# Moving the attention mask from TensorE to VectorE, one compare for five one-hots, and an earlier weighing product

## The chip, the cores and the metric

The kernel runs on one core of a Trainium2 chip. Its metric is the device time of one execution in microseconds (us): the median of three executions is 6540.24 us (6534.82 to 6548.97). The engines named below are TensorE (PE in the rows; PEld is its loading of weights), VectorE (DVE), ScalarE (ACT), GpSimd (POOL, which here issues gathers) and SyncE (SP, which issues stores).

## The reference, cut to what matters

Two graph layers over 6250 nodes with 256 features and 200,000 edges, each followed by a residual and a layer norm. The change lies in the second layer:

```python
transformed = einsum('ni,rio->rno', x, W) + b[:, None, :]     # 6 relations
agg = zeros((6, 6250, 256)).at[edge_types, dst].add(transformed[edge_types, src])
s = transpose(agg, (1, 0, 2))                                 # 6 rows for each node
q, k, v = split(s @ in_proj_w.T + in_proj_b, 3)               # 4 heads of 64
scores = einsum('nrhd,nshd->nhrs', q, k) / sqrt(64)           # 6 x 6 for each node and head
probs = softmax(scores, axis=-1)
attn = einsum('nhrs,nshd->nrhd', probs, v)
out = ((attn @ attn_out_w.T + attn_out_b).mean(axis=1) + x) @ proj_w.T + proj_b
```

A row of scores joins only the six relation rows of the same node.

## The kernel before, in words

The first three stages sort the edges into chunks (`prepare_phase`), compute the first layer (`attend_phase`, `update_phase`) and write the relation rows of all nodes to HBM. The last stage, `relate_mix_phase`, takes some 2900 us of the 6551 us and is all that the change touches, but for the type of one table that `prepare_phase` writes.

A visit is one group of 21 nodes with their 6 relation rows: 126 rows. There are 25 units of 12 visits, 300 visits in all. The stage runs two pipelines side by side. The first sums edges. GpSimd gathers 128 rows of 256 features for each chunk (L1892, a ring of 32 chunks), VectorE makes a one-hot matrix of 128 edges by 126 target rows for each chunk (L2278), TensorE multiplies the two (`sums`, L1937, three PSUM banks in turn), and VectorE adds each product to a running sum that is kept or restarted by a flag (`add_sum`, L2288). The flags come from the table `keep`; ScalarE copies five at a time (L2203) once the rows of those chunks have landed. SyncE stores finished sums to HBM. There are 25 chunks for 4 visits, that is 6.25 for each, and this pipeline runs 20 turns ahead of the second one: at the start of the stage 20 turns do sums alone, at the end 20 visits have no sums.

The second pipeline is the attention of a visit v. TensorE computes the scores of its 4 heads into two PSUM banks: first an identity product writes the mask (0 within a node, a huge negative number elsewhere) into each bank (L1960), then the heads' products are added to it (L1968). VectorE takes the row maxima from PSUM (`maxima`, L2307, two reduces) and scales them (`over`, L2315). ScalarE takes the exponentials of the four heads from PSUM with the row sums (`exps`, L2104). VectorE makes the reciprocals of the sums and a weight matrix from them (`shares`, L2321 and L2325, in the next visit). TensorE weighs (`weigh`, L1995), ScalarE copies (L2125, `copy_shares`), TensorE turns the result (`turn_shares`, L2002), ScalarE copies again (L2131, `copy_gt`), TensorE multiplies with the visit's summed rows (`gather`, L2013) and ScalarE copies the result into `ut` (L2138, `copy_u`). The last four steps share one PSUM bank, `p_m`.

The order of the work is written out by hand: every engine runs its own list in order, and the engines meet by semaphores alone. In turn v TensorE does: mask and scores of v; two sums; the weighing of v-2; in three of twelve turns the output products of the unit before; queries and keys (L1950) for a later visit; two more sums; in half of the turns transposes; the turning of the shares of v-2; the other sums; `gather` of v-3. VectorE does: maxima and `over` of v, `shares` of v-1, then the additions of the turn's sums, with five one-hots after each fifth sum. ScalarE does: the flag copies, DMA issues in some turns, the exponentials of v, then the copies of v-2 and v-3 in the order above.

```python
def scores(v, i, x):
    if past(v, 1):
        eng.wait_ge(pr_done, v)          # the exponentials of v-1 have been read
```
```python
def weigh(v, x):
    eng.wait_ge(gd_done, v + 1)
    if past(v, 2):
        eng.wait_ge(u_done, v - 1)       # the bank p_m has been read by copy_u(v-2)
```

Of the kernel before, what the change touches and what calls it, by code (L numbers as in the profile page):

```python
# [5 lines left out]
ALU = mybir.AluOpType  # L6
ACT = mybir.ActivationFunctionType
# [7 lines left out]
P = 128  # L15
# [83 lines left out]
def past(i, n):  # L99

    return not isinstance(i, int) or i >= n


def prepare_phase(nc, a, t):


    with ExitStack() as ctx:
# [3 lines left out]
        keep = s.sb("keep", [P, G1 * P])  # L111
# [1540 lines left out]
def relate_mix_phase(nc, a, out, t):  # L1652


    with ExitStack() as ctx:
# [11 lines left out]
        keep = s.sb("keep", [P, G1 * P])  # L1667
# [23 lines left out]
        mask = s.sb("mask", [WR, 2 * WR], BF16)  # L1691
# [56 lines left out]
        sc_ps = s.sem("sc_ps")  # L1748
        top_done = s.sem("top_done")
# [62 lines left out]
        with nc.Block() as block:  # L1812
# [88 lines left out]
            def _(eng):  # L1901
# [13 lines left out]
                eng.wait_ge(mask_step, 4)  # L1915
# [38 lines left out]
                def scores(v, i, x):  # L1954

                    if past(v, 1):
                        eng.wait_ge(pr_done, v)
                    for e in range(2):

                        eng.matmul(p_sc[e][0:WR, 0:2 * WR], t.ident_b[0:WR, 0:WR], mask[:, :],  # L1960
                                   start=True, stop=False)
                    if x % 4 == 0:
                        eng.wait_ge(qk_done, i * 12 + x + 4)
                    at = slice(WR * x, WR * x + WR)
                    for b in range(2):
                        for e in range(2):
                            rows = slice(HD * e, HD * e + HD)
                            mm = eng.matmul(p_sc[e][0:WR, WR * b:WR * b + WR], qk[rows, b, at],  # L1968
                                            qk[rows, 2 + b, at], start=False, stop=(b == 1))
                            if b == 1:  # L1970
                                mm.then_inc(sc_ps, 1)
# [77 lines left out]
                def turn(k, r, i, x):  # L2049
# [12 lines left out]
                    scores(v, i, x)  # L2062
                    for c, q in todo[0:2]:
                        sums(k, c, q)
                    if past(v, WEIGH):
                        weigh(v - WEIGH, (x - WEIGH) % SBW)
# [28 lines left out]
            def _(eng):  # L2095
                act = nc.scalar.activation

                def exps(v, x):
# [4 lines left out]
                    for h in range(H):  # L2103
                        ins = act(pr[x % 4][:, h, :], p_sc[h % 2][0:WR, WR * (h // 2):WR * (h // 2) + WR], ACT.Exp,  # L2104
                                  bias=ntop[x % 2][:, h:h + 1], scale=HD ** -0.5,
                                  accum_out=den[x % 4][:, h:h + 1])
# [141 lines left out]
                eng.wait_ge(mask_step, 4)  # L2248
# [11 lines left out]
            def _(eng):  # L2260
# [12 lines left out]
                def one_hots(k, g):  # L2273

                    if g % 5 == 0:
                        eng.wait_ge(rw_set, k * 3 + g // 5 + 1)
                    for q in range(5 * g, 5 * g + 5):
                        ins = v_.tensor_scalar(oh[:, q % OR, :], t.iota[:, 0:WR], rw[:, q % IR:q % IR + 1], None,  # L2278
                                               ALU.is_equal)
                    ins.then_inc(hot, 1)  # L2280
# [21 lines left out]
                def maxima(v, x):  # L2302
                    eng.wait_ge(sc_ps, v * 2 + 2)
                    if past(v, 2):
                        eng.wait_ge(ntop_done, v - 1)
                    for e in range(2):
                        v_.tensor_reduce(top[x % 2][:, e:H:2],  # L2307
                                         p_sc[e][0:WR, 0:2 * WR].rearrange("p (b m) -> p b m", b=2),
                                         AXX, ALU.max).then_inc(top_done, 1)

                def over(v, x):
                    eng.wait_ge(top_done, v * 2 + 2)
# [98 lines left out]
                eng.wait_ge(mask_step, 2)  # L2411
                for h in range(2):
                    v_.tensor_copy(mask[:, WR * h:WR * h + WR], same[:, :]).then_inc(mask_step, 1)
# [18 lines left out]
def resnorm_gnn(nc, a, out):  # L2432
    with ExitStack() as ctx:
# [3 lines left out]
                  for n in ("src", "dst", "edge_type_6", "edge_type_64")}  # L2437
# [5 lines left out]
                     for k, (dt, width) in enumerate(((I32, G2 * P), (F32, G1 * P), (F32, G1 * P), (U16, G1 * P),  # L2443
# [64 lines left out]
```

## Time and profile before

| what | value |
|---|---|
| median of three executions | 6540.24 us |
| the profiled execution | 6552.83 us |
| its span in the trace | 6551.1 us, 135674 instructions |
| PE busy over the span | 5206.5 us, 79% |
| DVE busy | 4026.0 us, 61% |
| ACT busy | 2472.2 us, 38% |
| POOL busy | 3452.1 us, 53% |
| mean granted clock of TensorE | 0.91 |

Busy is the time in which the engine has an instruction of the program running; register, semaphore and DMA-issuing instructions don't count. The chain that ended last is followed back from the last instruction, at each step to what released it or to the instruction in front of it on its engine; "issue" in it is time in which the engine waited for nothing that the profile shows, and "another core or an unknown queue" (in other views "remote") is a wait whose releaser the profile can't name. Ends of matmuls are modelled.

### The profile page before, as it was taken

Reading aid. Unit: us, or ns where it says so; the run is one execution under the profiler, and the core shown is the slowest. Engines: PE = TensorE matmul, PEld = TensorE weight load, DVE = VectorE, ACT = ScalarE, POOL = GpSimd, SP = SyncE. Lnnn points to the kernel's source line nnn. Section 1 sums busy time; section 2 is a strip of 40 time slices with the busy share of each in tenths; the row PEclk is TensorE's granted clock in tenths of the full one; section 3 lists DMA queues with packets and bytes.
Section 4 is the critical chain, followed back from the end, with each engine's and each line's share of the span. In section 5 each row is a group of like instructions: output and inputs, shape, how many; then the busy total and the mean of one; then the engine's idle time right before and its main releaser. Section 6 shows DMA issues by size and latency. Waiting matters only on the chain. (4 is left out here: it accounts for less than half of the span.)

```text
span 6551.1 us, 135674 instructions
## 1 busy us (share of the span) xinstructions
PE 5206.5 (79%) x35890; PEld 3584.2 (55%) x35891; DVE 4026.0 (61%) x12083; ACT 2472.2 (38%) x9191; POOL 3452.1 (53%) x3692
## 2 busy tenths in 40 slices
PE   5557777777777777777789578888888888888887
PEld 3346555555556656556645245555555555555554
DVE  4546666666666666666677456666666666666662
ACT  3334444444444444444422023333333433333334
POOL 3345555555555555555534565555555555555540
PEclk8878998899988898998989789999999999999998
DMA  4466666666666666666556444444444434444431
GB/s 140 136 198 185 188 188 188 186 188 188 189 186 189 190 189 189 188 192 183 164 176 219 131 135 123 128 118 132 121 128 123 129 117 123 122 125 119 124 109 31
DMA packets 530351, 1012.11 MB, mean 154 GB/s; under 512 B 78656, under 2 KB 315796, under 8 KB 530050
## 3 DMA queue, kind: packets, MB, share of 16 engines
q0 software_dynamic: 222064, 682.28, 36.4%
q1 hardware_dynamic: 182776, 177.93, 8.6%
q10 hardware_dynamic: 125274, 149.65, 7.6%
q14 instruction: 200, 1.64, 0.1%
q8 instruction: 37, 0.61, 0.0%
HBM read 877.62 MB, written 135.15 MB: 155 GB/s over the span
## 5 line engine op out<-in xcount | busy, mean ns | idle before, releaser
L932 POOL DMA_INDIRECT at_kv<-kv_rows,at_idx x1760 | 1675.3, 952 | 1257.3 <-remote 511.3
L1892 POOL DMA_INDIRECT rm_xg<-tx_rows,rm_src x1568 | 1490.4, 951 | 1180.6 <-PE rm_pa L1937 558.5
L1937 PE MATMUL rm_pa<-rm_xg,rm_oh 128*126 x3750 | 1114.5, 417 | 218.3 <-DVE rm_acc L2288 109.5
L2288 DVE SCALAR_TENSOR_TENSOR rm_acc<-rm_acc,rm_kp,rm_pa 126x256 f32<-126x256 f32 x1875 | 897.2, 478 | 493.7 <-PE rm_pa L1937 203.9
L1937 PEld LDWEIGHTS rm_pa<-rm_xg,rm_oh 128*126 128x126 f32 x3750 | 662.4, 197 | 581.5 <-issue 490.6
L1064 PE MATMUL at_p_o<-at_kv,at_pt 128*64 128x129 f32 x7040 | 558.6, 301 | 510.5 <-DVE at_pt L1185 340.2
L1123 ACT ACTIVATE at_ex<-at_p_s,at_ntop 128x128 f32<-128x128 f32 x1760 | 502.8, 368 | 1003.9 <-DVE at_ntop L1200 616.7
L1218 DVE SCALAR_TENSOR_TENSOR at_acc<-at_acc,at_fac,at_p_o 128x129 f32<-128x129 f32 x1760 | 612.7, 348 | 279.2 <-remote 136.8
L1064 PEld LDWEIGHTS at_p_o<-at_kv,at_pt 128*64 128x64 f32 x7040 | 437.5, 149 | 602.2 <-issue 587.6
L1029 PE MATMUL at_p_k<-g_ident,at_kv 128*128 128x128 f32 x3520 | 628.6, 305 | 90.6 <-issue 82.5
L2104 ACT ACTIVATE rm_pr<-rm_psc,rm_ntop 126x126 f32<-126x126 f32 x1200 | 422.9, 365 | 655.2 <-DVE rm_ntop L2315 441.1
L1192 DVE TENSOR_REDUCE at_cmax<-at_p_s 128x4 f32<-128x512 f32 x440 | 301.2, 685 | 541.8 <-DMA pre_rows_i<-pad_edge_type,pre_edge_i 489.6
L1950 PE MATMUL rm_pq<-rm_xt,rm_wt 128*128 128x504 f32 x1200 | 607.8, 631 | 0.0
L1029 PEld LDWEIGHTS at_p_k<-g_ident,at_kv 128*128 128x128 f32 x3520 | 499.9, 160 | 155.5 <-issue 122.9
L2307 DVE TENSOR_REDUCE rm_top<-rm_psc 126x2 f32<-126x252 f32 x600 | 223.6, 414 | 539.2 <-remote 367.5
L1047 PE MATMUL at_p_s<-at_kt,at_own 128*64 128x128 f32 x7040 | 524.6, 288 | 20.0 <-issue 19.5
L1099 ACT ACTIVATE at_kt<-at_p_k,at_bk 128x512 f32<-128x512 f32 x440 | 303.5, 690 | 562.2 <-DMA pre_rows_i<-pad_edge_type,pre_edge_i 342.0
L1047 PEld LDWEIGHTS at_p_s<-at_kt,at_own 128*64 128x64 f32 x7040 | 404.4, 142 | 142.5 <-issue 141.0
L1033 PE MATMUL at_p_k<-at_hot,at_relw 128*128 128x512 f32 x880 | 470.7, 535 | 9.3 <-issue 9.3
L1116 ACT ACTIVATE at_own<-at_rec 128x128 f32 x1760 | 396.8, 298 | 141.3 <-issue 135.4
L1054 PE MATMUL at_p_t<-g_ident,at_ex 128*128 128x128 f32 x1760 | 349.2, 320 | 76.7 <-issue 75.2
L2278 DVE TENSOR_SCALAR rm_oh<-g_iota,rm_rw 128x126 f32<-128x126 f32 x1875 | 404.5, 293 | 0.0
(315 smaller groups left out, 6998.9 us busy)
## 6 DMA issues: line engine op xcount, KB each, us to landing
at_row<-rows ACTq DMA_DIRECT2D x220, 256.0 KB
agg_rows<-rm_acc SPq DMA_DIRECT2D x300, 126.0 KB
rm_st<-agg_rows ACTq DMA_DIRECT2D x75, 504.0 KB
rm_srow<-agg_rows ACTq DMA_DIRECT2D x75, 504.0 KB
tx_rows<-up_tx SPq DMA_DIRECT2D x49, 768.0 KB, 3.6
at_kv<-kv_rows,at_idx POOLq DMA_INDIRECT x1760
rm_xg<-tx_rows,rm_src POOLq DMA_INDIRECT x1568
sums<-at_acc SPq DMA_DIRECT2D x196, 64.5 KB
```

The source lines that it names most:

```text
L932: eng.indirect_dma_start(out=kv[j][:, c, 16:16 + KV], out_offset=None, in_=t.kv, in_offset=bass.IndirectOffsetOnAxis(ap=idx[:, o:o + 1], a ...
L1029: eng.matmul(p_k[k][:, c * P:c * P + P], kv[j][:, c, KAT + P * k:KAT + P * k + P], t.ident[:, :], start=(c == 0), stop=False, is_transpose ...
L1033: eng.matmul(p_k[k][:, :], relw[:, :].bitcast(F32R), hot[j % 2][:, :], start=False, stop=True).then_inc(k_ps, 1)
L1047: mm = eng.matmul(p_s[j % 2][64 * k:64 * k + 64, at], own[:, o, 64 * k:64 * k + 64], kt[j % 2][:, k, c, :], start=False, stop=(c == CH - 1))
L1064: mm = eng.matmul(p_o[b][64 * k:64 * k + 64, VE * (c % 2):VE * (c % 2) + VE], pt[j % 2][:, c, 64 * k:64 * k + 64], kv[j][:, c, VAT[k]:VAT[ ...
L1123: ins = act(ex[j % 4][:, c, :], p_s[j % 2][:, P * c:P * c + P], ACT.Exp, bias=ntop[j % 2][:, c:c + 1])
L1218: v.scalar_tensor_tensor(acc[:, o, :], acc[:, (o - 1) % ACCS, :], fac[j % 4][:, c:c + 1], p_o[c // 2][:, VE * (c % 2):VE * (c % 2) + VE], ...
L1892: eng.indirect_dma_start(out=xg[:, g % XR, :], out_offset=None, in_=t.tx, in_offset=bass.IndirectOffsetOnAxis(ap=of[:, g:g + 1], axis=0),) ...
L1937: eng.matmul(p_a[q % BANKS][0:WR, 0:D], oh[:, q % OR, :], xg[:, bass.ds(at[q], 1), :].rearrange("p g c -> p (g c)"), start=True, stop=True ...
L1950: mm = eng.matmul(p_q[:, 0:QP], wt[:, k, c, :], xt[piece][:, k, :], start=(k == 0), stop=(k == 1))
L2104: ins = act(pr[x % 4][:, h, :], p_sc[h % 2][0:WR, WR * (h // 2):WR * (h // 2) + WR], ACT.Exp, bias=ntop[x % 2][:, h:h + 1], scale=HD ** -0 ...
L2288: v_.scalar_tensor_tensor(acc[:, q % AR, :], acc[:, (q - 1) % AR, :], kp[0:WR, q % AR:q % AR + 1], p_a[q % BANKS][0:WR, 0:D], ALU.mult, AL ...
```

## The change

- `scores` writes no mask any more; each of the four products starts its own region of the banks. It waits for `apart_done` of the visit before, not for `pr_done`.
- `maxima` runs two VectorE additions, one for each bank, that read the scores from PSUM and the fp32 mask `same` from SBUF and write all four heads into `apart` (two buffers in SBUF); behind a wait for them one reduce takes the maxima of four heads. The exponentials read `apart`.
- Five one-hots come from one `tensor_tensor` compare with both inputs broadcast.
- TensorE weighs directly behind the scores, ahead of the first two sums.
- `keep` is bfloat16 (in `prepare_phase` too), `mask` is gone.

```diff
-        keep = s.sb("keep", [P, G1 * P])
+        keep = s.sb("keep", [P, G1 * P], BF16)
...
-        mask = s.sb("mask", [WR, 2 * WR], BF16)
+        apart = [s.sb(f"apart{i}", [WR, H, WR]) for i in range(2)]
...
                     if past(v, 1):
-                        eng.wait_ge(pr_done, v)
-                    for e in range(2):
-
-                        eng.matmul(p_sc[e][0:WR, 0:2 * WR], t.ident_b[0:WR, 0:WR], mask[:, :],
-                                   start=True, stop=False)
+                        eng.wait_ge(apart_done, v * 2)
...
-                                            qk[rows, 2 + b, at], start=False, stop=(b == 1))
+                                            qk[rows, 2 + b, at], start=True, stop=True)
...
                     scores(v, i, x)
+                    if past(v, WEIGH):
+                        weigh(v - WEIGH, (x - WEIGH) % SBW)
                     for c, q in todo[0:2]:
                         sums(k, c, q)
-                    if past(v, WEIGH):
-                        weigh(v - WEIGH, (x - WEIGH) % SBW)
...
-                        ins = act(pr[x % 4][:, h, :], p_sc[h % 2][0:WR, WR * (h // 2):WR * (h // 2) + WR], ACT.Exp,
+                        ins = act(pr[x % 4][:, h, :], apart[x % 2][:, h, :], ACT.Exp,
...
-                    for q in range(5 * g, 5 * g + 5):
-                        ins = v_.tensor_scalar(oh[:, q % OR, :], t.iota[:, 0:WR], rw[:, q % IR:q % IR + 1], None,
-                                               ALU.is_equal)
-                    ins.then_inc(hot, 1)
+                    o, r = 5 * g % OR, 5 * g % IR
+                    v_.tensor_tensor(oh[:, o:o + 5, :], t.iota[:, 0:WR].unsqueeze(1).to_broadcast([P, 5, WR]),
+                                     rw[:, r:r + 5].unsqueeze(2).to_broadcast([P, 5, WR]), ALU.is_equal).then_inc(hot, 1)
...
                     if past(v, 2):
+                        eng.wait_ge(pr_done, v - 1)
                         eng.wait_ge(ntop_done, v - 1)
                     for e in range(2):
-                        v_.tensor_reduce(top[x % 2][:, e:H:2],
+                        v_.tensor_tensor(apart[x % 2][:, e:H:2, :],
                                          p_sc[e][0:WR, 0:2 * WR].rearrange("p (b m) -> p b m", b=2),
-                                         AXX, ALU.max).then_inc(top_done, 1)
+                                         same[:, :].unsqueeze(1).to_broadcast([WR, 2, WR]), ALU.add
+                                         ).then_inc(apart_done, 1)
+                    eng.wait_ge(apart_done, v * 2 + 2)
+                    v_.tensor_reduce(top[x % 2][:, :], apart[x % 2][:, :, :], AXX, ALU.max).then_inc(top_done, 1)
```

## Rows read from the trace of the kernel before

**Rows 1.** Windows: us; busy us (instructions) of PE, PEld, DVE, ACT, POOL; PEclk, DMA, GB/s.

```profile
3700.00:3800.00 100.00, 58.86 (x152) 33.64 (x152) 51.03 (x155) 2.47 (x13) 63.01 (x67) 0.72 0.40 115
5000.00:5100.00 100.00, 87.68 (x505) 56.77 (x505) 64.20 (x210) 35.76 (x150) 57.12 (x60) 0.98 0.43 125
```

**Rows 2.** The chain that ended last, 3800 to 6400 us: shares by line.

```profile
by line: another core or an unknown queue 19.1%; PE rm_pa L1937 15.6%; issue 13.6%; DVE rm_acc L2288 9.4%; PE rm_pq L1950 9.0%; DVE rm_oh L2278 5.3%; PE rm_psc L1968 3.6%; ACT rm_pr L2104 3.4%; PE rm_pm L2013 2.6%; DVE rm_top L2307 2.6%; PE
```

**Rows 3.** The page's chain, shares of the whole span by line.

```profile
PE rm_pa L1937 7%; DVE rm_acc L2288 4%; PE rm_pq L1950 4%; DVE rm_oh L2278 2%; PE rm_psc L1968 2%; ACT rm_pr L2104 2%; PE rm_pm L2013 1%; DVE rm_top L2307 1%; PE rm_pm L1995 1%; PE rm_prow L2028 1%; PE rm_psc L1960 1%; PE rm_prow L2035 0%; PE rm_pm L2002 0%; PE rm_prow L2044 0%
```

**Rows 4.** Waits, 3800 to 6500 us: total us, times, longest us.

```profile
POOL rm_xg L1892 <- PE rm_pa L1937: 548.5, 377, 4.9
...
DVE rm_top L2307 <- remote: 367.5, 152, 5.9
...
PE rm_pa L1937 <- DVE rm_acc L2288: 103.2, 105, 3.4
...
PEld rm_pm L2002 <- ACT rm_shr L2125: 95.8, 86, 3.4
...
ACT rm_shr L2125 <- remote: 77.6, 41, 4.7
...
PE rm_pm L1995 <- ACT rm_ut L2138: 33.5, 24, 2.4
```

**Rows 5.** Timeline of a smooth visit: start, us, instruction [idle before].

```profile
5710.00 0.57 PE L2013 MATMUL rm_pm<-rm_gt,rm_srow 126*128 126x84 f32 x4
5710.21 1.06 DVE L2278 TENSOR_SCALAR rm_oh<-g_iota,rm_rw 128x126 f32<-128x126 f32 x5
...
5710.41 0.38 PE L1960 MATMUL rm_psc<-rm_mask,g_ident_b 126*126 126x252 bf16 x2
...
5710.61 0.31 ACT L2138 ACTIVATE rm_ut<-rm_pm 128x168 f32<-128x168 f32 x1 [1.12 <-issue]
...
5710.72 0.71 PE L1968 MATMUL rm_psc<-rm_qk 64*126 64x126 f32 x8
...
5711.36 1.13 PE L1937 MATMUL rm_pa<-rm_xg,rm_oh 128*126 x4
...
5712.42 0.42 PE L1995 MATMUL rm_pm<-rm_pr,rm_gd 126*32 126x126 f32 x8
```

**Rows 6.** Groups by line and shape, 3800 to 6551 us: count, busy us, mean ns, idle before.

```profile
L2278 DVE TENSOR_SCALAR rm_oh<-g_iota,rm_rw 128x126 f32<-128x126 f32 x1780 | 383.7, 293 | 0.0
...
L2307 DVE TENSOR_REDUCE rm_top<-rm_psc 126x2 f32<-126x252 f32 x600 | 223.6, 414 | 539.2 <-remote 367.5 <-PE rm_psc L1968 143.6 <-issue 27.3
...
L2125 ACT ACTIVATE rm_shr<-rm_pm 128x126 f32<-128x126 f32 x300 | 85.5, 285 | 82.7 <-remote 77.6 <-PE rm_pm L1995 2.9 <-issue 1.8
...
L2325 DVE TENSOR_TENSOR rm_gd<-rm_member,rm_rden 126x84 f32<-126x84 f32 x300 | 74.5, 248 | 16.4
...
L2333 DVE TENSOR_TENSOR rm_xb<-rm_x,rm_proj_b 126x512 f32<-126x512 f32 x25 | 17.1, 683 | 0.0
```

**Rows 7.** Timeline of visits at the end, without sums.

```profile
6449.15 0.71 PE L1968 MATMUL rm_psc<-rm_qk 64*126 64x126 f32 x8
...
6449.93 0.74 DVE L2307 TENSOR_REDUCE rm_top<-rm_psc 126x2 f32<-126x252 f32 x2 [4.17 <-PE rm_psc L1968]
...
6450.71 0.17 DVE L2315 TENSOR_SCALAR rm_ntop<-rm_top 126x4 f32<-126x4 f32 x1
...
6454.16 0.71 PE L1968 MATMUL rm_psc<-rm_qk 64*126 64x126 f32 x8
```

**Rows 8.** Groups of the first layer, from the page.

```profile
L1192 DVE TENSOR_REDUCE at_cmax<-at_p_s 128x4 f32<-128x512 f32 x440 | 301.2, 685 | 541.8 <-DMA pre_rows_i<-pad_edge_type,pre_edge_i 489.6
...
L1116 ACT ACTIVATE at_own<-at_rec 128x128 f32 x1760 | 396.8, 298 | 141.3 <-issue 135.4
```

**Rows 9.** Timeline of a visit whose copy into ut starts late.

```profile
5721.93 0.31 ACT L2138 ACTIVATE rm_ut<-rm_pm 128x168 f32<-128x168 f32 x1 [4.02 <-remote]
...
5722.39 0.42 PE L1995 MATMUL rm_pm<-rm_pr,rm_gd 126*32 126x126 f32 x8 [1.77 <-ACT rm_ut L2138]
```

**Rows 10.** Waits at the head of the stage, 3674 to 3850 us.

```profile
ACT rm_kp L2203 <- POOLq L1877: 45.5, 1, 45.5
```

More of the change, by code:

```diff
@@ L1666, in relate_mix_phase @@
         row = s.sb("row", [P, G1 * P])
-        keep = s.sb("keep", [P, G1 * P])
+        keep = s.sb("keep", [P, G1 * P], BF16)
         need = s.sb("need", [1, G1 * P // 5, 2], U16)
@@ L1748, in relate_mix_phase @@
         sc_ps = s.sem("sc_ps")
+        apart_done = s.sem("apart_done")
         top_done = s.sem("top_done")
@@ L1914, in _ @@
                            stop=True).then_inc(mask_ps, 1)
-                eng.wait_ge(mask_step, 4)
+                eng.wait_ge(mask_step, 2)
                 eng.wait_ge(wt_done, 10)
@@ L2247, in _ @@
                 eng.wait_ge(tables_in, 16 * TABLES)
-                eng.wait_ge(mask_step, 4)
+                eng.wait_ge(mask_step, 2)
                 each(eng, turn)
@@ L2304, in maxima @@
                     if past(v, 2):
+                        eng.wait_ge(pr_done, v - 1)
                         eng.wait_ge(ntop_done, v - 1)
                     for e in range(2):
-                        v_.tensor_reduce(top[x % 2][:, e:H:2],
+                        v_.tensor_tensor(apart[x % 2][:, e:H:2, :],
                                          p_sc[e][0:WR, 0:2 * WR].rearrange("p (b m) -> p b m", b=2),
-                                         AXX, ALU.max).then_inc(top_done, 1)
+                                         same[:, :].unsqueeze(1).to_broadcast([WR, 2, WR]), ALU.add
+                                         ).then_inc(apart_done, 1)
+                    eng.wait_ge(apart_done, v * 2 + 2)
+                    v_.tensor_reduce(top[x % 2][:, :], apart[x % 2][:, :, :], AXX, ALU.max).then_inc(top_done, 1)
                 def over(v, x):
-                    eng.wait_ge(top_done, v * 2 + 2)
+                    eng.wait_ge(top_done, v + 1)
                     if past(v, 2):
@@ L2410, in _ @@
                 v_.tensor_scalar(same[:, :], p_sc[1][0:WR, 0:WR], -1.0, BIG, ALU.add, ALU.mult).then_inc(mask_step, 1)
-                eng.wait_ge(mask_step, 2)
-                for h in range(2):
-                    v_.tensor_copy(mask[:, WR * h:WR * h + WR], same[:, :]).then_inc(mask_step, 1)
                 for g in range(2):
@@ L2442, in resnorm_gnn @@
         t.tables1 = [nc.dram_tensor(f"tables1_{k}", [P if k < 2 else 1, width], dt, kind="Internal").ap()
-                     for k, (dt, width) in enumerate(((I32, G2 * P), (F32, G1 * P), (F32, G1 * P), (U16, G1 * P),
+                     for k, (dt, width) in enumerate(((I32, G2 * P), (F32, G1 * P), (BF16, G1 * P), (U16, G1 * P),
                                                       (U16, NW), (I32, NW), (I32, 2 * NU),
```

## The prediction

> **What bounds the kernel now.** I read the busy shares by windows first. At the head of the last stage, where the sums run alone, 100 us hold 67 gathers and TensorE is busy for 59 us; in the middle 100 us hold 60 gathers, TensorE is busy for 87.7 us and VectorE for 64.2 us [rows 1]. So gathering is not the bound in the middle: GpSimd waits 548.5 us there for TensorE to free a place in the ring [rows 4]. TensorE is nearest to the bound, with 12% left idle.
>
> The chain of waits says what these 12% are. Between 3800 and 6400 us (2600 us, some 280 visits of 9.3 us; the other 20 run without sums at the end) TensorE's lines lead, but VectorE's additions, its one-hots and its maxima hold 9.4%, 5.3% and 2.6%, and 19.1% is time whose releaser the profile can't name [rows 2]. I take most of the last for signals of TensorE that arrive later than the modelled end of the matmul: VectorE waits 367.5 us in 152 visits for the scores in that way [rows 4], while in the visits at the end it starts 0.07 us after the scores' modelled end (6449.15 + 0.71, then 6449.93) [rows 7]. In such a visit a second path decides, and TensorE waits for it: scores, maxima, exponentials, copy of the shares. TensorE's loader waits for that copy in 86 visits, and the sums wait for VectorE's additions 105 times [rows 4]. So there are two paths: TensorE's own work, in perhaps two thirds of the visits, and the way through VectorE and ScalarE in the rest.
>
> **The change part by part.** The mask. In a smooth visit the identity products start at 5710.41 and the scores at 5710.72, so 0.31 us of TensorE go [rows 5]; over 280 visits 87 us, if the path always passes there. The page's chain gives the mask line 1% of the span, 65 us, a rounded figure (33 to 98) [rows 3]. I take 80 us off, with 33 to 93 as ends.
>
> The maxima. Two additions over 252 elements take the place of two reduces over 252. Between the tensor_tensor of 84 elements (248 ns) and that of 512 (683 ns) lie 1.016 ns an element, so one of 252 takes 248 + 168 x 1.016 = 419 ns, against 414 ns for the reduce [rows 6]; the pair stays at the 0.74 us that two reduces take [rows 7]. Input from PSUM does not show in the 414 ns row, so I add nothing; 0.1 us either way is the end. New is the third instruction, a reduce over 504 elements. The reduce over 512 takes 685 ns [rows 8], so 0.68 us, behind a wait for the additions; such a step costs 0.04 us (reduces end at 6450.67, the next dependent instruction starts at 6450.71) [rows 7]. That is 0.72 us more between the scores and the exponentials (no less than 0.41 us, the row of the smaller reduce). Queued behind the new wait on VectorE are the scaling, the shares and the additions of this turn's sums; the sums wait for these through the three banks.
>
> Who pays the 0.72 us? The maxima hold 2.6% of 2600 us on the chain, 68 us, at 0.75 us a visit: 90 visits [rows 2]. These pay in full: 90 x 0.72 = +65 us. That number lies beside the 86 visits in which the loader waits for the copy behind them [rows 4]. In the other 190 TensorE has work in between (two sums, the weighing, queries and keys, two more sums), and a part of them has less than 0.72 us to spare. No row gives this slack; the ends are nothing and 190 x 0.72 = 137 us. I take about one visit in seven, +20 us, near the lower end because the unnamed waits of VectorE average 2.4 us (367.5 us in 152 visits): visits fall apart into late ones, which already pay above, and early ones with time to spare, and few stand at the edge.
>
> The one-hots. Five take 1.06 us [rows 5]; one tensor_tensor over 630 elements takes, on the same line, 248 + 546 x 1.016 = 803 ns [rows 6]. So 0.26 us go from each of 375 groups, 96 us of VectorE. What counts is what of them is on the path: 5.3% of 2600 us, 138 us [rows 2], of which a quarter goes: -34 us. Ends: nothing, since at the head of the stage the gathers decide anyway [rows 1], and -96 us.
>
> The exponentials from SBUF. ScalarE's copy of 128 x 126 from PSUM takes 285 ns, that of 128 x 128 from SBUF 298 ns [rows 6, 8]: 0.013 us each, 0.05 us for four, on the same 90 visits +5 us (ends -3 and +15, the copies being another function). The Trainium skill, "VectorE: DVE Perf Modes", section "The TRN2 errata — SBUF-src ops pay a fixed extra latency per instruction", speaks against this move: it states 224 fixed cycles for ScalarE from SBUF and 172 from PSUM at 1.2 GHz. By that page an estimate is 43 ns each, 0.17 us a visit, +15 us here in place of +5, and +52 us were it on the path of every visit.
>
> The weighing. It moves ahead of two sums, 1.06 us (5711.36 to 5712.42) [rows 5]. It needs the bank that ScalarE's copy into ut frees. In the smooth visit that copy ends at 5710.92; without the mask the scores would be issued from 5710.41 to 5711.05, and the weighing would follow without a wait, but with only 0.13 us to spare [rows 5]. In a visit like the late one (copy from 5721.93, weighing at 5722.39 after 1.77 us of idling) the wait grows by up to 1.06 + 0.31 us [rows 9]; there are 24 such now [rows 4], so up to +33 us. On the other side ScalarE's copy of the shares waits 77.6 us in 41 visits for the weighing's signal [rows 4]; with the weighing 1.06 us earlier up to 41 x 1.06 = 43 us of that go. I count the two against each other, 0, ends -43 and +33.
>
> The rest. The wait of the scores for the additions of the visit before, in place of its exponentials, gives nothing: `gather` stands between, and ScalarE's copy that it needs comes after those exponentials in ScalarE's order. VectorE's new wait for the exponentials of v-2 was in `over` already. The smaller flag table costs nothing: ScalarE's first flag copy waits 45.5 us for the signal of landed rows, not for the table [rows 10]. No DMA moves.
>
> The end of the stage. Its 20 visits run on the second path alone, 5.01 us each (6449.15 to 6454.16) [rows 7]. Here everything counts: 0.72 + 0.05 - 0.31 = +0.46 us each, +9 us.
>
> **The sum.** -80 + 65 + 20 - 34 + 5 + 0 + 9 = -15 us. It is made against the profiled execution: 6552.83 us, of which 6551.1 us are span and 1.7 us lie around it; it ran 12.6 us (0.19%) above the median of 6540.24 us. From that median the time is 6525 us; with the middling errors of the terms 6500 to 6550.
>
> **Rivals.** First, TensorE alone is the bound and the longer way through VectorE mostly fits into waits that are there anyway. Then the mask gives all its 87 us, the one-hots 34 us, the new reduce costs its lower 0.41 us in 90 visits, 37 us, and the end 9 us: -75 us, 6465 us. For it speaks TensorE's 88% and VectorE's idle 539 us in front of the maxima [rows 1, 6]; against it, that the loader waits for ScalarE in 86 visits already.
>
> Second, slower: the way from the scores to the copy of the shares decides in nearly every visit. Its place is the turning of the shares on TensorE; its price is 0.46 us in 280 visits, +129 us, less 34 us of one-hots, plus 9 us at the end: +104 us, 6644 us. It decides from the point where the spare time at that turning is under 0.46 us in more than half of the visits. For it: 105 waits for additions and 86 for the copy [rows 4]. Against it: the 90 visits that the chain gives the maxima [rows 2].
>
> Third, slower as well, but at another place: TensorE stands idle at the weighing, since 0.13 us to spare is next to nothing. If 80 visits lose 0.6 us there, besides the 24 with 33 us in all, and the copy of the shares gains nothing, it is +81 us on the forecast, 6606 us at worst; with half of that 6565 us.
>
> Fourth, the change does nothing measurable, because the late signals of TensorE, whose cause I don't know, take up whatever is won: 6540 us. The gathers themselves would stop a gain only later: at 67 in 100 us [rows 1] and 1600 of them (the code's count, 5.33 a visit) they need 8.0 us a visit, 1.3 us under the present 9.3.
>
> **How the numbers follow.** The forecast, two paths that nearly cancel, gets 0.40; TensorE alone 0.22; the long way in every visit 0.20; the wait at the weighing 0.12; nothing 0.06. A measurement of this kernel tells about 0.2% (13 us) from no change. The forecast's own range straddles that bound: about half of it is faster, two fifths the same. So faster 0.22 + 0.21 = 0.43, same 0.16 + 0.06 + 0.02 = 0.24, slower 0.33. The range runs from 6455 us, past the first rival, to 6605 us; most of the second rival and a rest of the first lie outside, some 0.2.
>
> **What would show it.** Right: no L1960; TensorE's wait for the copy of the shares in more than 86 visits, up to some 120; the additions pair near 0.75 us, the reduce near 0.68 us, the compare near 0.80 us; the end's visits near 5.5 us; VectorE's busy share higher by some 0.4 us a visit. Wrong: a middle visit shorter by over 0.25 us with no new waits (first rival); waits for the copy of the shares in most visits (second); TensorE's idle time in front of the weighing well over the 33.5 us of now (third); a compare or a reduce whose duration is off by a third.

## The result, and the profile after

The changed kernel takes 6580.85 us (median of 10 runs, 6572.22 to 6595.88), the kernel before 6543.65 us beside it (10 runs): a ratio of 1.0058, with an interval of 1.0048 to 1.0069. It is 37 us slower. The forecast was 6525 us, faster; the time lies inside the range of 6455 to 6605 us, and nearest to the third rival.

The profiled execution of the changed kernel took 6564.75 us, with a span of 6563.0 us. It is shorter than any of the ten timed runs. From the first product of the scores to the last its visits take 2683.8 us (3846.3 to 6530.1), those of the profiled execution before 2669.9 us (3847.2 to 6517.1). So the two traces hold 14 of the 37 us: below, shares, waits and durations are read from them, and the differences in time from the medians.

The windows answer to [rows 1], with the same columns; the last line is the middle of the stage in one piece:

```profile
3700.00:3800.00 100.00, 65.33 (x169) 37.41 (x170) 50.56 (x102) 2.47 (x13) 64.46 (x66) 0.68 0.41 115
5000.00:5100.00 100.00, 86.37 (x475) 57.35 (x474) 68.76 (x166) 40.68 (x157) 59.94 (x60) 0.93 0.46 125
3900.00:6400.00 2500.00, 2126.04 (x11675) 1432.32 (x11677) 1670.98 (x4043) 989.87 (x3821) 1408.59 (x1433) 0.93 0.43 123
```

The last of these lines in the kernel before:

```profile
3900.00:6400.00 2500.00, 2184.34 (x12251) 1410.71 (x12249) 1581.52 (x5140) 957.41 (x3830) 1359.52 (x1431) 0.96 0.42 123
```

The identity products took about 0.31 us in each of 274 visits of these 2500 us, 85 us. TensorE's busy time fell by only 58 us (2184.34 to 2126.04) and its idle time rose by 58 (315.66 to 373.96), while the visits in the 2500 us are as many as before (2184 matmuls of the weighing in both). The other 27 us are other work of TensorE that became longer: the sums take 1034.6 us in place of 997.3 (422 ns for a matmul instead of 410), and the granted clock is 0.93 in place of 0.96. So the work that went was paid back in the same window, and the view of the groups says where. These are the matmuls of the sums, the weighing and the turning of the shares, 3900 to 6400 us (count, busy us, mean ns, idle before and what ended it), first before:

```profile
L1937 PE MATMUL rm_pa<-rm_xg,rm_oh 128*126 x3422 | 997.3, 410 | 133.0 <-DVE rm_acc L2288 96.4 <-issue 32.9
...
L1995 PE MATMUL rm_pm<-rm_pr,rm_gd 126*32 126x126 f32 x2184 | 119.9, 293 | 40.9 <-ACT rm_ut L2138 33.5 <-issue 7.2
...
L2002 PE MATMUL rm_pm<-g_ident,rm_shr 128*126 128x128 f32 x274 | 81.2, 296 | 66.9 <-ACT rm_shr L2125 57.5 <-issue 7.9
```

and after:

```profile
L1938 PE MATMUL rm_pa<-rm_xg,rm_oh 128*126 x3416 | 1034.6, 422 | 221.6 <-DVE rm_acc L2284 168.8 <-issue 50.3
...
L1992 PE MATMUL rm_pm<-rm_pr,rm_gd 126*32 126x126 f32 x2184 | 122.9, 299 | 80.3 <-ACT rm_ut L2135 63.6 <-issue 15.5
...
L1999 PE MATMUL rm_pm<-g_ident,rm_shr 128*126 128x128 f32 x273 | 83.6, 306 | 17.3 <-ACT rm_shr L2122 10.4 <-issue 6.6
```

The idle time ahead of the weighing doubled (40.9 to 80.3 us), that ahead of the sums rose by 88.6 us, and that ahead of the turning, where the forecast looked for more, fell by 49.6: when TensorE has been held at the weighing or at the sums, it finds the shares copied when it comes to the turning.

VectorE did what the working said of it. The groups of the stage (3800 us to its end), which answer to [rows 6]:

```profile
L2275 DVE TENSOR_TENSOR rm_oh<-g_iota,rm_rw 128x630 f32<-128x630 f32 x355 | 286.8, 808 | 0.0
...
L2309 DVE TENSOR_REDUCE rm_top<-rm_apart 126x4 f32<-126x504 f32 x300 | 203.4, 678 | 10.4
...
L2101 ACT ACTIVATE rm_pr<-rm_apart,rm_ntop 126x126 f32<-126x126 f32 x1200 | 464.6, 388 | 707.9 <-DVE rm_ntop L2315 335.2 <-DVE rm_rden L2321 282.8 <-issue 79.0
```

The waits of 3800 to 6500 us, which answer to [rows 4] (us, times, longest):

```profile
POOL rm_xg L1893 <- PE rm_pa L1938: 597.7, 401, 4.5
...
DVE rm_apart L2304 <- remote: 268.6, 94, 6.7
...
PE rm_pa L1938 <- DVE rm_acc L2284: 187.6, 122, 5.7
...
PE rm_pm L1992 <- ACT rm_ut L2135: 63.6, 35, 5.0
...
PEld rm_pm L1999 <- ACT rm_shr L2122: 40.4, 57, 2.5
```

And the visits at the end, without sums, which answer to [rows 7]:

```profile
6432.72 0.71 PE L1965 MATMUL rm_psc<-rm_qk 64*126 64x126 f32 x8
...
6438.34 0.71 PE L1965 MATMUL rm_psc<-rm_qk 64*126 64x126 f32 x8
...
6459.07 0.75 DVE L2304 TENSOR_TENSOR rm_apart<-rm_psc,rm_same 126x252 f32<-126x252 f32 x2 [5.17 <-PE rm_psc L1965]
...
6459.85 0.68 DVE L2309 TENSOR_REDUCE rm_top<-rm_apart 126x4 f32<-126x504 f32 x1
...
6460.56 0.17 DVE L2315 TENSOR_SCALAR rm_ntop<-rm_top 126x4 f32<-126x4 f32 x1
```

The shortest visit there takes 5.6 us (6432.72 to 6438.34) against 5.01 before.

### The profile page after: what moved, and what is told of

Read it like the earlier page. It is cut to its first block and busy times, and to the rows that moved or that the text cites. A ratio compares the mean times of both kernels' runs of the same rounds, so it can differ in the third digit from the quotient of the medians.

```text
span 6563.0 us, 133742 instructions
## 1 busy us (share of the span) xinstructions
PE 5170.9 (79%) x35290; PEld 3626.0 (55%) x35291; DVE 4124.9 (63%) x10881; ACT 2507.4 (38%) x9191; POOL 3502.5 (53%) x3692
## 5 line engine op out<-in xcount | busy, mean ns | idle before, releaser
L1893 POOL DMA_INDIRECT rm_xg<-tx_rows,rm_src x1568 | 1541.6, 983 | 1141.9 <-PE rm_pa L1938 613.2
L1938 PE MATMUL rm_pa<-rm_xg,rm_oh 128*126 x3750 | 1158.8, 430 | 310.1 <-DVE rm_acc L2284 210.6
L1938 PEld LDWEIGHTS rm_pa<-rm_xg,rm_oh 128*126 128x126 f32 x3750 | 681.5, 203 | 711.8 <-issue 649.0
L2101 ACT ACTIVATE rm_pr<-rm_apart,rm_ntop 126x126 f32<-126x126 f32 x1200 | 464.6, 388 | 707.9 <-DVE rm_ntop L2315 335.2
L2304 DVE TENSOR_TENSOR rm_apart<-rm_psc,rm_same 126x252 f32<-126x252 f32 x600 | 223.4, 414 | 450.0 <-remote 268.6
L1185 DVE COPY at_pt<-at_p_t 128x512 f32<-128x512 f32 x440 | 298.9, 679 | 120.1 <-remote 119.0
```

The costliest lines, as they stand in the source:

```text
L1893: eng.indirect_dma_start(out=xg[:, g % XR, :], out_offset=None, in_=t.tx, in_offset=bass.IndirectOffsetOnAxis(ap=of[:, g:g + 1], axis=0),) ...
L1938: eng.matmul(p_a[q % BANKS][0:WR, 0:D], oh[:, q % OR, :], xg[:, bass.ds(at[q], 1), :].rearrange("p g c -> p (g c)"), start=True, stop=True ...
L2101: ins = act(pr[x % 4][:, h, :], apart[x % 2][:, h, :], ACT.Exp, bias=ntop[x % 2][:, h:h + 1], scale=HD ** -0.5, accum_out=den[x % 4][:, h: ...
```

## The experiments

Three accounts of the 37 us were set against each other. A: the longer way from the scores through VectorE to the exponentials costs more than the mask's product gave. B: the weighing, moved ahead of two sums, waits for ScalarE's copy into `ut`. C: the broad compare, with two inputs from SBUF, holds up the gathers and with them the stage. The kernels were timed beside the kernel before in four groups, each on a chip of its own, and each ratio is to the kernel before of its own group: it took 6621.85 us in the group of `a_weigh_back`, `a_old_onehots`, `a_mask_only` and `b_no_mask`, and 6540.59 to 6547.82 us in the others. Where a ratio is given in us, it is a share of 6544 us. The only trace of the kernel before is the one shown above, which belongs to none of these groups, so idle times are set against it across groups.

**The weighing.** One kernel is the changed one with the weighing back in its old place, the other is the kernel before with that move alone.

```
 # a_weigh_back
                     scores(v, i, x)
-                    if past(v, WEIGH):
-                        weigh(v - WEIGH, (x - WEIGH) % SBW)
                     for c, q in todo[0:2]:
                         sums(k, c, q)
+                    if past(v, WEIGH):
+                        weigh(v - WEIGH, (x - WEIGH) % SBW)
```

> The changed kernel with the weighing again behind the first two sums. Theory A (the longer way through VectorE costs the time: the sums' waits for its additions rose from 103 to 188 us): no change within 0.2%, 6570 to 6590 us. Theory B (the weighing now stands where TensorE must wait for the copy into ut; TensorE's idle time in front of it rose from 43.5 to 82.9 us): 25 to 50 us faster than the changed kernel, 6530 to 6555 us, and that idle time back near 43 us.

> The kernel before with the weighing directly behind the scores, nothing else. Theory A: no change within 0.2%, or a gain of up to 40 us from the copy of the shares that no longer waits (77.6 us in 41 visits). Theory B: 25 to 50 us slower than before.

Measured: 1.0004 (0.9991 to 1.0018) with the weighing back, so 0.0054 of the 0.0058 are gone with this one move; 1.0052 (1.0035 to 1.0069) for the move alone, +34 us. Both ways the move of the weighing is worth about the whole slowdown. Groups of the changed kernel with the weighing back, 3900 to 6400 us:

```profile
L1938 PE MATMUL rm_pa<-rm_xg,rm_oh 128*126 x3364 | 1015.5, 421 | 157.0 <-DVE rm_acc L2284 119.8 <-issue 33.6
...
L1992 PE MATMUL rm_pm<-rm_pr,rm_gd 126*32 126x126 f32 x2160 | 120.6, 297 | 35.4 <-ACT rm_ut L2135 30.8 <-issue 4.6
```

and of the kernel before with the weighing moved:

```profile
L1937 PE MATMUL rm_pa<-rm_xg,rm_oh 128*126 x3388 | 1011.2, 416 | 202.6 <-DVE rm_acc L2288 159.3 <-issue 40.0
...
L1995 PE MATMUL rm_pm<-rm_pr,rm_gd 126*32 126x126 f32 x2168 | 121.1, 297 | 103.1 <-ACT rm_ut L2138 68.4 <-issue 34.3
```

With the weighing back the idle time ahead of it fell from 80.3 to 35.4 us, as B expected. With the move alone it went from 40.9 to 103.1 us (68.4 of them put down to the copy into `ut`, 33.5 before), and that ahead of the sums from 133.0 to 202.6. The second rise is what account A was to explain, and here VectorE's way is untouched. So a longer wait for the additions is no sign of A by itself.

Two more places for the weighing in the kernel before: behind the first of the two sums, and behind the queries and keys, further back than it was.

```
 # b_weigh_one
-                    for c, q in todo[0:2]:
+                    for c, q in todo[0:1]:
                         sums(k, c, q)
                     if past(v, WEIGH):
                         weigh(v - WEIGH, (x - WEIGH) % SBW)
+                    for c, q in todo[1:2]:
+                        sums(k, c, q)
 # b_weigh_keys
-                    if past(v, WEIGH):
-                        weigh(v - WEIGH, (x - WEIGH) % SBW)
...
                         queries_keys(*ahead(i, x))
+                    if past(v, WEIGH):
+                        weigh(v - WEIGH, (x - WEIGH) % SBW)
```

> The kernel before with the weighing behind the first of the two sums, half the way of the move. If its loss comes from TensorE reaching the weighing before the copy into ut has ended (theory B), the loss grows with the way: 8 to 25 us slower than before, of the 34 us that the whole way cost. A loss that came from the order of weighing and sums as such, whatever the wait, would be all there or not at all.

> The kernel before with the weighing moved the other way, behind queries and keys. Theory B: the 42 us for which TensorE idles in front of it fall to under 15 us, and the time falls by 10 to 35 us, unless the copy of the shares, which waits for the weighing (77.6 us now), takes it back; then within 0.3% of before on either side.

Measured: 1.0018 (1.0005 to 1.0031) behind one sum and 1.0027 (1.0015 to 1.0038) behind the keys. With two, one and no sums ahead of the weighing the time rises by 0, 0.18 and 0.52%, and the idle time ahead of it is 40.9, 53.0 and 103.1 us. Behind one sum the idle time of TensorE as a whole did not rise, though; there the granted clock is 0.94 in place of 0.96 and the busy time 17 us higher, in a trace of the longest of its twelve runs (6571.84 us). Further back the weighing hardly waits, and the copy of the shares behind it does. Groups of the kernel with the weighing behind the keys:

```profile
L1995 PE MATMUL rm_pm<-rm_pr,rm_gd 126*32 126x126 f32 x2176 | 115.0, 283 | 6.6 <-ACT rm_ut L2138 5.4 <-issue 0.9
...
L2125 ACT ACTIVATE rm_shr<-rm_pm 128x126 f32<-128x126 f32 x272 | 76.7, 282 | 202.9 <-PE rm_pm L1995 118.9 <-remote 73.8 <-issue 9.1
```

The copy waited 79.2 us before. So of the four places tried the one behind two sums is the fastest: on either side of it one of the two waits grows.

Is it the bank that the early weighing waits for? The kernel has no bank to spare, so the sums were cut from three banks to two as a control, and the free one was given to the weighing.

```
 # b_two_banks
-        BANKS, XR, OR, AR, IR = 3, 32, 15, 25, 75
+        BANKS, XR, OR, AR, IR = 2, 32, 15, 25, 75
 # both: the first sum of a unit waits for all additions before it
-                        eng.wait_ge(acc_done, c - BANKS + 1)
+                        eng.wait_ge(acc_done, c if q == first_chunk(LEAD) else c - BANKS + 1)
 # c_early_own_bank, on top of it
+        p_w = s.ps("pw", [P, 512])
...
+                    if past(v, 1):
+                        eng.wait_ge(shr_done, v)
...
-                        mm = eng.matmul(p_m[32 * h:32 * h + 32, 0:WR], gd[x % 4][:, h, :], pr[x % 4][:, h, :],
+                        mm = eng.matmul(p_w[32 * h:32 * h + 32, 0:WR], gd[x % 4][:, h, :], pr[x % 4][:, h, :],
...
+                    if past(v, WEIGH):
+                        weigh(v - WEIGH, (x - WEIGH) % SBW)
                     for c, q in todo[0:2]:
                         sums(k, c, q)
```

In the bank of its own the weighing no longer waits for `copy_u`, but for the copy of the shares of the visit before. The wait for `copy_u` moves to `turn_shares`, which is then the first to write `p_m`.

> Control: the kernel before with two PSUM banks for the sums instead of three. Each sum then waits for VectorE's addition two sums back: slower, by 1 to 4%.

> The control with the weighing directly behind the scores and in the bank that the sums gave up, so that it waits for no copy into ut. Theory B: the loss of the early weighing (+0.52% in the shared bank) is gone, no slower than the control, and TensorE's idle time in front of it under 20 us. If the loss comes from the order as such: again 0.4 to 0.6% above the control.

Measured: 6599.30 us for the control (1.0081, 1.0061 to 1.0101) and 6576.80 us with the early weighing in its own bank (1.0056, 1.0038 to 1.0075), where the same move in the shared bank cost 34 us. The ratios differ by 16 us and the medians by 22; the intervals overlap a little, so a gain is likely, and a loss of the size of 34 us is ruled out. Groups of the control, 3900 to 6400 us:

```profile
L1937 PE MATMUL rm_pa<-rm_xg,rm_oh 128*126 x3351 | 1032.1, 422 | 201.7 <-DVE rm_acc L2288 143.0 <-issue 44.9
```

and of the kernel with the bank of its own:

```profile
L1938 PE MATMUL rm_pa<-rm_xg,rm_oh 128*126 x3392 | 1053.4, 425 | 271.6 <-DVE rm_acc L2291 210.1 <-issue 45.8
...
L1994 PE MATMUL rm_pw<-rm_pr,rm_gd 126*32 126x126 f32 x2168 | 118.4, 291 | 0.0
...
L2128 ACT ACTIVATE rm_shr<-rm_pw 128x126 f32<-128x126 f32 x271 | 77.4, 286 | 12.0 <-remote 12.0
```

The weighing waits for nothing, and the copy of the shares for 12.0 us instead of the control's 98.1. The idle time ahead of the sums rose by 70 us again (201.7 to 271.6), as much as with the shared bank (133.0 to 202.6), and this time without a loss. So that rise comes with the early place and is not its price; what is gone with the loss is the wait for the bank. B stands, with one step open: no run has the early weighing in the shared bank beside two banks for the sums, and in the control the weighing idles for 14.4 us only (40.9 with three banks), so the move might have cost less there in any case. With two banks for the sums the kernel is slower than before in both forms, so this is no way to a faster one.

**The mask.** Its product left out, its product written twice, and the move to VectorE without the other two edits:

```
 # b_no_mask (the scores' products then start their regions themselves)
-                    for e in range(2):
-                        eng.matmul(p_sc[e][0:WR, 0:2 * WR], t.ident_b[0:WR, 0:WR], mask[:, :],
-                                   start=True, stop=False)
 # b_mask_twice
+                    for e in range(2):
+                        eng.matmul(p_sc[e][0:WR, 0:2 * WR], t.ident_b[0:WR, 0:WR], mask[:, :],
+                                   start=True, stop=True)
                     for e in range(2):
                         eng.matmul(p_sc[e][0:WR, 0:2 * WR], t.ident_b[0:WR, 0:WR], mask[:, :],
                                    start=True, stop=False)
 # a_mask_only: the changed kernel, the weighing in its old place and five compares
```

> The kernel before without the mask: TensorE's two identity products a visit are left out and nothing takes their place, so the softmax runs over all 126 columns. It measures what their removal alone is worth. By the prediction -80 us (33 to 93): 6450 to 6510 us. If TensorE were not the bound: no change.

> The kernel before with the mask written twice: two more identity products a visit, 0.31 us of TensorE by the prediction's row. If TensorE's work decides everywhere: +87 to +96 us, 1.3 to 1.5%. If the other waits take up a part of any shift of TensorE (the removal gave 32 us): about +30 to +50 us, 0.5 to 0.8%.

> The change of the mask alone: weighing and one-hots as before, mask added by VectorE. Theory A: as slow as the changed kernel or slower, 6575 to 6610 us. Theory B: 6530 to 6555 us. Theory C: 6550 to 6570 us. By the prediction's terms without one-hots and weighing: -80 + 65 + 20 + 5 + 9 = +19 us on the kernel before.

Measured: 0.9952 (0.9935 to 0.9970) without the product, a gain of 31 us (20 to 43); 1.0034 (1.0022 to 1.0046) with it twice, 22 us more; 1.0051 (1.0033 to 1.0069) for the move to VectorE. The timeline of a visit with the product written twice:

```profile
5717.50 0.38 PE L1960 MATMUL rm_psc<-rm_mask,g_ident_b 126*126 126x252 bf16 x2
5717.72 0.38 PE L1964 MATMUL rm_psc<-rm_mask,g_ident_b 126*126 126x252 bf16 x2
...
5718.03 0.71 PE L1972 MATMUL rm_psc<-rm_qk 64*126 64x126 f32 x8
```

The second pair adds 0.22 us, 66 us in 300 visits, and costs 22; the product's 0.31 us are 93 us in 300 visits, and leaving it out gives 31. In both directions about a third of TensorE's time counts. Without the product a part of the rest turned up as idle time ahead of the sums (164.5 us, 133.0 in the trace of before). The granted clock of the whole execution, as a mean over the runs of a group, was 0.899 without the product and 0.904 for the kernel before beside it; with the product twice it was 0.912 and 0.909, and the idle time of TensorE in the 2500 us was lower (283 us, 316 in the trace of before).

From 0.9952 to 1.0051 the way through VectorE and ScalarE costs 0.0099, 65 us (some 16 to either side). That is account A, and it is true of this part.

Two smaller kernels on the mask: its product issued one step earlier (the mask of the next visit, ahead of the product that gathers), and the changed kernel with the exponentials reading the scores from PSUM again. The second leaves the mask out of its exponentials, and its scores wait for the exponentials of the visit before once more.

```
 # b_mask_ahead
+                    if x + 1 < SBW or another(i):
+                        eng.wait_ge(pr_done, v + 1)
+                        write_mask()
                     if past(v, GATHER):
 # a_exp_psum
-                        eng.wait_ge(apart_done, v * 2)
+                        eng.wait_ge(pr_done, v)
...
-                        ins = act(pr[x % 4][:, h, :], apart[x % 2][:, h, :], ACT.Exp,
+                        ins = act(pr[x % 4][:, h, :], p_sc[h % 2][0:WR, WR * (h // 2):WR * (h // 2) + WR], ACT.Exp,
```

> The kernel before with the mask of the next visit written ahead of the product with the summed rows, where TensorE waits for ScalarE's copy in some visits. The work is the same. If these waits cover it: 10 to 30 us faster than before, from the 62.7 us that TensorE idles there; at the end of the stage 0.3 us a visit. If TensorE has no idle time to give there: no change.

> The changed kernel with the exponentials read from PSUM as before, without the mask in them (the mask is left out of the exponentials, VectorE still makes the masked copy and takes its maxima). It measures ScalarE's reading from SBUF: one exponential 388 ns against 365 before. If that counts on the path in every visit: 4 x 0.02 to 0.04 x 300 = 25 to 50 us faster than the changed kernel; if as predicted: 5 to 15 us; 0 if the copy of the shares has time to spare.

Measured: 0.9998 (0.9988 to 1.0008) for the first: the idle time ahead of the weighing rose from 40.9 to 61.0 us and took what was won. The second gave 1.0041 (1.0025 to 1.0057) against 1.0058 for the changed kernel; the intervals overlap, so a gain of some 11 us is likely and not shown, and the earlier wait of the scores is in it too. The duration is certain:

```profile
L2101 ACT ACTIVATE rm_pr<-rm_psc,rm_ntop 126x126 f32<-126x126 f32 x1092 | 384.9, 365 | 642.1 <-DVE rm_rden L2321 279.7 <-DVE rm_ntop L2315 235.8 <-issue 112.4
```

365 ns from PSUM, 388 ns from SBUF.

**The one-hots.** The changed kernel with five compares again, and the kernel before with the one compare:

```
 # a_old_onehots (b_new_onehots is the same edit the other way)
-                    v_.tensor_tensor(oh[:, o:o + 5, :], t.iota[:, 0:WR].unsqueeze(1).to_broadcast([P, 5, WR]),
-                                     rw[:, r:r + 5].unsqueeze(2).to_broadcast([P, 5, WR]), ALU.is_equal).then_inc(hot, 1)
+                    for q in range(5 * g, 5 * g + 5):
+                        ins = v_.tensor_scalar(oh[:, q % OR, :], t.iota[:, 0:WR], rw[:, q % IR:q % IR + 1], None,
+                                               ALU.is_equal)
+                    ins.then_inc(hot, 1)
```

> The changed kernel with five one-hots by five compares again. Theory A: slower by up to 35 us, since VectorE works 96 us more. Theory B: no change. Theory C (the broad compare with two inputs from SBUF holds up GpSimd's gathers, whose mean rose from 951 to 983 ns, and with them the stage): 15 us or more faster than the changed kernel. Under any of them the gathers' mean goes back to about 951 ns if the compare is what stretches them.

> The kernel before with five one-hots by one compare, nothing else. By the prediction -34 us, from VectorE's time on the chain. Theory A: 0 to 35 us faster. Theory C: 15 us or more slower, gathers' mean near 983 ns.

Measured: 1.0089 (1.0068 to 1.0110) with five compares, so the one compare is worth 0.0031 in the changed kernel, 20 us; 0.9973 (0.9960 to 0.9986) in the kernel before, 18 us. C falls as an account of the loss, and still its observation is true. The gathers with five compares in the changed kernel, and then with one in the kernel before:

```profile
L1893 POOL DMA_INDIRECT rm_xg<-tx_rows,rm_src x1408 | 1337.0, 950 | 1163.1 <-PE rm_pa L1938 666.2 <-issue 389.0 <-remote 107.9
```

```profile
L1892 POOL DMA_INDIRECT rm_xg<-tx_rows,rm_src x1433 | 1403.6, 979 | 1038.2 <-PE rm_pa L1937 496.3 <-issue 389.3 <-remote 152.3
```

With the one compare a gather takes 979 ns and not 950, and the stage is faster all the same: GpSimd waits 496.3 us for TensorE in any case, and the longer gathers come out of that.

Two combinations were then run for a faster kernel: the one compare with no mask at all, as a bound, and with the mask issued ahead.

```
 # b_no_mask_onehots = b_no_mask and b_new_onehots together
 # b_ahead_onehots = b_mask_ahead and b_new_onehots together
```

> The kernel before without the mask's products (the mask is left out as in b_no_mask) and with five one-hots by one compare. If what TensorE saved by the mask was taken up by its waits for VectorE's additions, a VectorE that works less frees more of it: below the product of the two ratios, under 0.990. If it was taken up by something else: the product, 0.9925, or above.

> A version that may beat both: the kernel before with five one-hots by one compare and the mask of the next visit written ahead of the product with the summed rows. From the two alone (0.9973 and 0.9998): 0.996 to 0.998 of before.

Measured: 0.9961 (0.9948 to 0.9973) and 0.9980 (0.9967 to 0.9993). If the two gains of the first added up it would be 0.9925. They do not. In its trace TensorE idles longer ahead of the turning of the shares:

```profile
L1998 PE MATMUL rm_pm<-g_ident,rm_shr 128*126 128x128 f32 x278 | 84.5, 304 | 108.6 <-ACT rm_shr L2121 91.3 <-issue 15.6
```

66.9 us were lost there before, and 88.1 with the one compare alone. The mean clock of its runs is lower too (0.903, beside 0.909 for the kernel before); no run tells the two apart. The second is no better than the one compare alone. So the kernel before with the one compare, 6527.30 us beside 6547.82, is the simplest version that beats both.

## Why the prediction was wrong, by its own steps

One way through the three edits has a measured ratio at each stop: the move of the mask 1.0051, with the one compare 1.0004, with the weighing in its new place 1.0058. In us of 6544 that is +33, -31 and +35, together +37. The intervals of these are some 10 us wide to either side, and the edits are not independent: alone in the kernel before the compare gives 18 us, not 31.

- **The mask, -80 us: failed, it gave 31** (20 to 43; the stated lower end was 33). The 0.31 us were read rightly. Wrong was the share of visits in which TensorE's own work decides: the step took nearly all of them, and the prediction's own two thirds would still have been twice too much. Two experiments in opposite directions say about one third. The trace had the number: the 65 us that the step set beside its 87 came from a chain whose shares are rounded to whole per cents, and in the chain of the stage alone [rows 2], further along its line than is printed there, the mask's product holds 1.3% of the 2600 us, 34 us. Much of a saving there becomes idle time ahead of the sums, and some a lower granted clock, for which the sum had no term.
- **The way through VectorE and ScalarE, 65 + 20 + 5 + 9 = +99 us: the sign was right, the size half as much again as the 65 us measured.** The 9 us at the end are already less 6 us of the mask there (0.31 us in 20 visits), which the measured 31 us hold as well; without that it is 105 us. Each duration held: 0.75 us for the pair of additions, 0.68 for the reduce, 0.03 us between them. The shortest visits at the end became 5.6 us long where 5.5 were forecast. Which of the two larger terms was too high is not shown: no run counts the visits that pay.
- **The exponentials, 13 ns each: low.** The rows say 23 ns (365 to 388). The Trainium skill, "VectorE: DVE Perf Modes", section "The TRN2 errata — SBUF-src ops pay a fixed extra latency per instruction", states 224 and 172 fixed cycles, by which an estimate is 43 ns; the measurement lies between the two.
- **The one-hots, -34 us: right in sign, somewhat high.** 18 to 31 us, by the kernel it is put into. The compare took 808 ns where 803 were worked out.
- **The weighing, 0 us: failed, it costs 35, at its upper end of 33.** The working named the 0.13 us to spare and the bank, and then set the waits against a gain of the copy of the shares as if both were equally sure. The copy does wait less (14.4 us with the move alone, 79.2 before), but the time did not fall with it: TensorE is held at the weighing and the sums. The third rival had the mechanism and the place, at a chance of 0.12. That the time also fell between its 6565 and 6606 us is in part luck: it added to the forecast's own sum, and it put 80 more visits at the weighing, where the trace has 35 in place of 24 waiting for that copy.
- **The sign that missed.** TensorE's loader was to wait for the copy of the shares in more than 86 visits; it waits in 57. The long way through VectorE shows at the sums and at the weighing instead, which come earlier in TensorE's order: with the move of the mask alone the idle time ahead of the sums is 181.9 us (133.0 before), ahead of the weighing 54.1 (40.9) and ahead of the turning 64.9 (66.9).

With the mask at 31 us and the weighing at 35 the same sum gives -31 + 105 - 34 + 35 = +75 us. So these two steps turned the sign; nearly all of what is left to the measured +37 is the 40 us by which VectorE's way was put too high. That the time lies inside the stated range is therefore luck in part: the misses of the mask and the weighing, 90 us, and that of VectorE's way, 40 us, run against each other.

What stays open: the signals of TensorE that arrive later than the modelled end of its matmuls. VectorE waits for them 268.6 us in the changed kernel and 367.5 before [rows 4]. No run here tells their cause. Why the move of the weighing costs 34 us while the idle time ahead of it grew by 62 us is not worked out either.

## What to carry to other kernels

When two paths take turns to decide, as here, only a part of a saving on one engine counts (a third of the mask's), and doubling that work is a cheap run that measures the part before anything is rewritten. The share of the work in the chain of its own stage, to a tenth of a per cent, said the same beforehand. An instruction that is moved forward in an engine's order takes its wait with it: set the spare time at the new place (0.13 us here) against how long the engine has been seen to wait there (1.77 us in [rows 9], 2.4 at most in [rows 4]), not against its smooth visit. Where a moved wait shortens another wait further down the same engine, as that for the shares here, do not count the second as a gain until a run shows it.

## What the runs showed of the hardware

A compare with two inputs from SBUF stretches the gather that GpSimd runs beside it. Timeline of the changed kernel:

```profile
5709.76 0.81 DVE L2275 TENSOR_TENSOR rm_oh<-g_iota,rm_rw 128x630 f32<-128x630 f32 x1
5709.84 1.54 POOL L1893 DMA_INDIRECT rm_xg<-tx_rows,rm_src  x1 [0.30 <-issue]
...
5711.69 0.95 POOL L1893 DMA_INDIRECT rm_xg<-tx_rows,rm_src  x1 [0.30 <-issue]
```

The gather beside the compare takes 1.54 us and the next one 0.95. Over the whole stage the 466 gathers that overlap a compare take 1073 ns in the mean, the other 1134 take 946. With five compares of one tensor and a scalar per partition the mean of all is 950 ns (979 with the one compare). In the kernel before just two gathers take over 1.1 us (1.24 and 1.26), and both run beside an addition of two SBUF tensors of 126x512 (L2333). The Trainium skill, "VectorE: DVE Perf Modes", section "Two Vector instructions with no wait between them", says that the second tensor input goes through "the second SBUF read interface, shared with GpSimd"; the 1.54 us agree with that.

A wait of TensorE can be followed by a lower clock. Windows of one stretch of the changed kernel (columns as in [rows 1]):

```profile
5714.00:5718.00 4.00, 1.21 (x5) 0.50 (x4) 2.80 (x8) 1.32 (x7) 1.89 (x2) 1.00 0.22 66
...
5719.00:5722.00 3.00, 3.00 (x20) 2.37 (x23) 1.84 (x4) 0.48 (x3) 2.09 (x3) 0.59 0.43 116
5722.00:5724.00 2.00, 2.00 (x12) 1.34 (x13) 0.00 (x0) 0.21 (x1) 0.95 (x1) 0.50 0.54 154
...
5728.00:5732.00 4.00, 4.00 (x35) 3.20 (x34) 3.66 (x8) 1.59 (x5) 1.89 (x2) 1.00 0.31 91
```

TensorE was busy for 1.21 of 4 us, and soon after it runs at half of its clock (0.50, 1.2 GHz and not 2.4), with all the work that the wait had put off. The eight matmuls of the scores take 1.22 us there:

```profile
5717.64 0.69 PE L1938 MATMUL rm_pa<-rm_xg,rm_oh 128*126 x2 [2.79 <-DVE rm_acc L2284]
...
5720.74 1.22 PE L1965 MATMUL rm_psc<-rm_qk 64*126 64x126 f32 x8
...
5729.91 0.71 PE L1965 MATMUL rm_psc<-rm_qk 64*126 64x126 f32 x8
```

0.71 us is their time at the full clock, which they have again from 5728 us. Over the middle of the stage the clock went from 0.96 to 0.93. How much of that comes from such waits is not shown, and the idle time as a whole does not tell the clock: with the weighing behind one sum TensorE idled for 298 of the 2500 us at a clock of 0.94, with the weighing's own bank for 327 us at 0.97.
